# A routed layer on one core: paced gathers, a bf16 inversion of the routing, and pair sums on two engines

**Trace summary.** How to read it: one execution, slowest core, us unless ns; L and a number is a source line. 1 busy time by engine, 2 the same in 40 slices (tenths; PEclk the granted TensorE clock), 3 DMA queues, 4 the chain that set the end, 5 groups by cost and what they waited for, 6 DMA issues and landing times.

```text
span 153.2 us, 2179 instructions
## 1 busy us (share of the span) xinstructions
PE 119.4 (78%) x682; PEld 102.2 (67%) x682; DVE 69.8 (46%) x202; ACT 63.4 (41%) x156; POOL 50.9 (33%) x75
## 2 busy tenths in 40 slices
PE   7699997989789979993921999999999999910000
PEld 7488896868689979972720878888888888700000
DVE  0559785986817797182011333433322212210981
ACT  4346983454710000354003456656575453500271
POOL 2009993670000001787772000025254354340000
PEclk9999999999955696899598579999999999995555
DMA  4899999902320000233332000000211112117724
GB/s 124 194 369 409 381 348 348 295 15 81 121 76 0 0 0 0 75 103 103 103 103 68 0 0 4 0 34 34 73 36 68 68 39 71 68 68 258 290 101 173
DMA packets 10633, 18.00 MB, mean 118 GB/s; under 512 B 1205, under 2 KB 7550, under 8 KB 10366
## 3 DMA queue, kind: packets, MB, share of 16 engines
q1 hardware_dynamic: 9086, 13.67, 26.2%
q0 software_dynamic: 1536, 4.20, 8.5%
HBM read 13.67 MB, written 4.19 MB: 117 GB/s over the span
## 4 chain that ended last, share of the span: by engine, by line
PE 52%; DVE 11%; issue 10%; DMA 9%; POOL 8%; ACT 5%; SPq 3%; ACTq 0%; POOLq 0%; DVEq 0%
PE ps L1089 16%; PE ps L1077 15%; PE ps L1087 5%; DMA wq<-in_w_q_t 5%; PE ps L913 3%; PE ps L1041 3%; DMA gT_hi<-pair_rows 2%; PE ps L1060 2%; PE ps L981 2%; POOL x L358 2%; DVE acc L876 2%; DVE stats L881 2%; POOL x L357 2%; DMA pair_rows<-kv,scatter_i 2%; SPq L292 2%
## 5 line engine op out<-in xcount | busy, mean ns | idle before, releaser
L530 ACT ACTIVATE g<-ps,b_step 128x128 f32<-128x128 f32 x46 | 14.4, 364 | 36.2 <-PE ps L1077 23.5
L397 POOL DMA_INDIRECT pair_rows<-kv,scatter_i x16 | 15.6, 972 | 39.4 <-DVE kv L862 39.4
L1077 PEld LDWEIGHTS ps<-early,w_now 128*128 128x128 f32 x184 | 25.3, 201 | 4.3 <-issue 2.8
L1077 PE MATMUL ps<-early,w_now 128*128 (+1 forms) x184 | 25.9, 287 | 2.5 <-issue 2.4
L1089 PE MATMUL ps<-wres,g 128*128 x92 | 27.8, 428 | 0.0
L862 DVE SCALAR_TENSOR_TENSOR kv<-ps,w_step,kv 128x256 f32 x23 | 11.1, 483 | 34.0 <-PE ps L1089 33.2
L1089 PEld LDWEIGHTS ps<-wres,g 128*128 128x128 f32 x92 | 16.8, 203 | 4.7 <-issue 0.7
L913 PE MATMUL ps<-ones 128*128 128x128 f32 x102 | 18.2, 355 | 1.0 <-POOL ones L337 1.0
L546 ACT COPY w_now<-wres 128x512 f32 x23 | 14.0, 617 | 11.1 <-issue 11.1
L913 PEld LDWEIGHTS ps<-ones 128*128 128x128 f32 x102 | 17.3, 265 | 1.3 <-POOL ones L337 1.0
L390 POOL DMA_INDIRECT gT_hi<-x_rows,gather_i x8 | 8.5, 1063 | 28.2 <-DVE gather_i L816 26.1
(11 more groups left out here) (157 smaller groups left out, 194.7 us busy)
## 6 DMA issues: line engine op xcount, KB each, us to landing
wres<-in_expert_w SPq DMA_DIRECT2D x8, 512.0 KB, 9.6
early<-in_x_t SPq DMA_DIRECT2D x4, 256.0 KB, 6.0
acc<-in_x_tok SPq DMA_DIRECT2D x1, 1024.0 KB, 9.0
rT<-in_rope_t SPq DMA_DIRECT2D x1, 1024.0 KB, 10.3
...
```

What stands on the lines that cost most here:

```text
L397: g_.indirect_dma_start(out=pair_rows[:, :], out_offset=bass.IndirectOffsetOnAxis(ap=scatter_i[:, i:i + 1], axis=0), in_=y_acc[:, i * D:(i ...
L530: a.activation(g[:, s % 2, m, :], two(H_BANK, s)[:, tile(m)], ACT.Gelu, bias=b1_step[:, s, m:m + 1]).then_inc(g_ok, 1)
L1077: last = nc.tensor.matmul(two(H_BANK, s)[:, tile(m)], w1_now[:, s % W1_SLOTS, k, tile(m)], x[:, tile(k)], start=k == 0, stop=k == KD - 1)
```

**Timings so far.**

| What | us |
|---|---|
| median of 3 runs (153.67 to 154.86) | 154.54 |
| the profiled execution, as timed | 154.99 |
| its span in the trace | 153.2 |
| TensorE busy, share of span | 119.4, 78% |
| VectorE busy | 69.8, 46% |
| ScalarE busy | 63.4, 41% |
| GpSimd busy | 50.9, 33% |

**Reference program.**

```python
def _L0_ffn_ref(hidden_states, gate_w, fc1_w, fc1_b, fc2_w, fc2_b, alpha):
    x = hidden_states.reshape(-1, H)
    probs = jax.nn.softmax(x @ gate_w, axis=-1)
    gate_score, gate_idx = jax.lax.top_k(probs, TOP_K)
    gate_score = gate_score / jnp.sum(gate_score, axis=-1, keepdims=True)
    onehot = jax.nn.one_hot(gate_idx, NUM_EXPERTS, dtype=x.dtype)
    combine = jnp.einsum('tk,tke->te', gate_score, onehot) * alpha[None, :]
    h = jnp.einsum('th,ehi->eti', x, fc1_w) + fc1_b[:, None, :]
    h = jax.nn.gelu(h, approximate=False)
    y = jnp.einsum('eti,eih->eth', h, fc2_w) + fc2_b[:, None, :]
    out = jnp.einsum('eth,te->th', y, combine)
...
x = _layernorm(x + _L0_attn_ref(x, ...), axis=-1)
x = _layernorm(x + _L0_ffn_ref(x, ...), axis=-1)
```

**Patch.**

1. **Gathers.** GpSimd issues the first four gathers as before; gather i from the fifth on waits for `xs_ok` to reach i-2, that is for slot tile i-3 to be copied out by VectorE.
2. **Inversion.** `lane_hot` becomes bf16 in a buffer of its own. Instead of number and weight, three small numbers that bf16 holds exactly (lane, tile, choice) are inverted first, in 48 columns; products and indicators alternate by groups of four. The weight is split into three bf16 parts and inverted by sixteen further products, later, between the first transposes and the first fc1; VectorE adds the three parts.
3. **Order on VectorE.** The plan moves behind `gather_i`; the first x_evict moves ahead of the bias preparation, the third ahead of the register loads.
4. **ScalarE.** The load of the Gelu table moves behind the last two copies of transposes; its 23 register loads are split, 3 before the first weight copies and 20 behind.
5. **Warm-up.** WARM_ROUTE becomes (7, 8, 8, 4); twelve products are added after the loop.
6. **Tail.** Eight loads of one token tile each. For odd tiles TensorE sums the two rows in PSUM by two products with the identity; VectorE sums the even tiles; statistics and normalisation read PSUM for odd tiles.

The diff, cut to its core:

```diff
+GATHERED_FIRST = 4
+
+WARM_TAIL = 12
...
-WARM_ROUTE = (10, 12, 4, 14)
+WARM_ROUTE = (7, 8, 8, 4)
...
-        lane_hot = rT[:].rearrange("p a s -> p (a s)").rearrange("p (i c) -> p i c", i=2 * T)
...
+        SUM_BANK = (0, 1, 2, 3)
+
+        def summed(t):
+
+            return ps[:, SUM_BANK[t // 2], 0:D] if t % 2 else acc[:, t, :]
...
             sp.wait_ge(scattered, 16 * TS)
-            for j in range(T // 2):
-                sp.dma_start(g_flat(j // 2)[:, (j % 2) * 4 * D:(j % 2 + 1) * 4 * D],
+            for t in range(T):
+                sp.dma_start(g_flat(t // 4)[:, (t % 4) * 2 * D:(t % 4 + 1) * 2 * D],
                              pair_rows.rearrange("(p t k) d -> p (t k d)", t=T, k=2)
-                             [:, j * 4 * D:(j + 1) * 4 * D]).then_inc(l_pair[j], 16)
+                             [:, t * 2 * D:(t + 1) * 2 * D]).then_inc(l_pair[t], 16)
...
+                if i >= GATHERED_FIRST:
+                    pool.wait_ge(xs_ok, i - GATHERED_FIRST + 2)
                 gather(i)
+            pool.wait_ge(scatter_ok, 1)
...
-            a.activation(table_unused[:, 0:1], eps[:], ACT.Gelu)
             x1_across(4)
             x1_across(6)
+            a.activation(table_unused[:, 0:1], eps[:], ACT.Gelu)
...
-            e_off = loaded(ACT_ENGINE, w_off, (E - 1) * D, "counts of E - 1 comparisons")
+            e_off = loaded(ACT_ENGINE, w_off, (E - 1) * D, "counts of E - 1 comparisons", 0, W1_SLOTS)
...
+            e_off += loaded(ACT_ENGINE, w_off, (E - 1) * D, "counts of E - 1 comparisons", W1_SLOTS, STEPS)
...
-            dve.wait_ge(th_ok, 1)
-            v.tensor_scalar(wt[:, 0, :], th[:], 0.5, 0.5, ALU.mult, ALU.add)
-            step(v.tensor_scalar(wt[:, 1, :], th[:], -0.5, 0.5, ALU.mult, ALU.add))
-            dve.wait_ge(ids_ok, 1)
-            step(v.tensor_tensor(values[:, :, 1], wt[:].rearrange("p k t -> p (k t)"), alp_of[:], ALU.mult))
...
-            v.tensor_tensor(tile_val[:], tile_hot[:].unsqueeze(2).to_broadcast([P, 2 * T, 2, TS]),
-                            values[:].unsqueeze(3).to_broadcast([P, 2 * T, 2, TS]), ALU.mult).then_inc(tile_val_ok, 1)
+            dve.wait_ge(ids_ok, 3)
             for i in range(0, 2 * T, 4):
+                v.tensor_tensor(tile_id[:, i:i + 4, :, :], tile_hot[:, i:i + 4, :].unsqueeze(2).to_broadcast([P, 4, 3, TS]),
+                                ids[:, i:i + 4, :].unsqueeze(3).to_broadcast([P, 4, 3, TS]), ALU.mult).then_inc(tile_id_ok, 1)
                 v.tensor_tensor(lane_hot[:, i:i + 4, :], lane.unsqueeze(1).to_broadcast([P, 4, P]),
                                 lane_of[:, i:i + 4].unsqueeze(2).to_broadcast([P, 4, P]),
                                 ALU.is_equal).then_inc(hot_ok, 1)
 
+            dve.wait_ge(th_ok, 1)
+            v.tensor_scalar(wt[:, 0, :], th[:], 0.5, 0.5, ALU.mult, ALU.add)
+            v.tensor_scalar(wt[:, 1, :], th[:], -0.5, 0.5, ALU.mult, ALU.add).then_inc(w_side, 1)
+
+            dve.wait_ge(inv_mm, 1)
+            lane_ps, tile_ps, choice_ps = (ps[:, INV_BANK, c * TS:(c + 1) * TS] for c in range(3))
+            v.tensor_scalar(slot_lane[:], lane_ps, float(T), None, ALU.mult).then_inc(route, 1)
+            steps[0] += 1
+            dve.wait_ge(route, steps[0])
+            v.tensor_tensor(gather_i[:], slot_lane[:], tile_ps, ALU.add).then_inc(idx_ok, 1)
...
-            dve.wait_ge(inv_mm, 1)
-            step(v.tensor_copy(scatter_i[:], ps[:, INV_BANK, 0:TS]))
-            v.tensor_scalar(gather_i[:], scatter_i[:], 1, None, ALU.logical_shift_right).then_inc(idx_ok, 1)
             v.tensor_scalar(y_off[:], tau_s[:], float(D), None, ALU.mult).then_inc(y_off_ok, 1)
-            step(v.tensor_scalar(odd_i[:], scatter_i[:], 1, None, ALU.bitwise_and))
-            v.tensor_scalar(first[:], odd_i[:], -1.0, 1.0, ALU.mult, ALU.add).then_inc(first_ok, 1)
+            v.tensor_scalar(first[:], choice_ps, -1.0, 1.0, ALU.mult, ALU.add).then_inc(first_ok, 1)
+            dve.wait_ge(idx_ok, 1)
+            v.scalar_tensor_tensor(out=scatter_i[:], in0=gather_i[:], scalar=2.0, in1=choice_ps,
+                                   op0=ALU.mult, op1=ALU.add).then_inc(scatter_ok, 1)
+
+            sides = [1]
+
+            def w_step_of(ins):
+                sides[0] += 1
+                ins.then_inc(w_side, 1)
+                dve.wait_ge(w_side, sides[0])
+
+            dve.wait_ge(w_side, 1)
+            w_step_of(v.tensor_tensor(w_of[:], wt[:].rearrange("p k t -> p (k t)"), alp_of[:], ALU.mult))
+            w_step_of(v.tensor_copy(w_parts[:, :, 0], w_of[:]))
+            w_step_of(v.tensor_tensor(w_rest[:, 0, :], w_of[:], w_parts[:, :, 0], ALU.subtract))
+            w_step_of(v.tensor_copy(w_parts[:, :, 1], w_rest[:, 0, :]))
+            w_step_of(v.tensor_tensor(w_rest[:, 1, :], w_rest[:, 0, :], w_parts[:, :, 1], ALU.subtract))
+            w_step_of(v.tensor_copy(w_parts[:, :, 2], w_rest[:, 1, :]))
+            v.tensor_tensor(tile_w[:], tile_hot[:].unsqueeze(2).to_broadcast([P, 2 * T, 3, TS]),
+                            w_parts[:].unsqueeze(3).to_broadcast([P, 2 * T, 3, TS]), ALU.mult).then_inc(tile_w_ok, 1)
+
             v.tensor_scalar(pick_b2[:], eps_s[0:BIAS_ROWS, :], row_e[0:BIAS_ROWS, :], None,
                             ALU.is_equal).then_inc(pick_ok, 1)
+            def x_evict(i):
+
+                dve.wait_ge(xs_mm, i + 1)
+                v.tensor_copy(xs[:, i * D:(i + 1) * D], two(XS_BANK, i)).then_inc(xs_ok, 1)
+
+            x_evict(0)
             plan_step(v.tensor_tensor(eps_hot[:], eps_s[:].unsqueeze(2).to_broadcast([P, STEPS, E]),
                                       expert_no.unsqueeze(1).to_broadcast([P, STEPS, E]), ALU.is_equal))
             plan_step(v.tensor_tensor(b1_part[:], eps_hot[:].unsqueeze(2).to_broadcast([P, STEPS, KD, E]),
                                       b1.rearrange("p e k -> p k e").unsqueeze(1).to_broadcast([P, STEPS, KD, E]),
                                       ALU.mult))
             v.reduce_sum(b1_step[:], b1_part[:], axis=AX_X).then_inc(b1_ok, 1)
-            v.tensor_copy(w_slot[:], ps[:, INV_BANK, TS:2 * TS])
-
-            def x_evict(i):
-
-                dve.wait_ge(xs_mm, i + 1)
-                v.tensor_copy(xs[:, i * D:(i + 1) * D], two(XS_BANK, i)).then_inc(xs_ok, 1)
-
-            x_evict(0)
             x_evict(1)
+            dve.wait_ge(w_mm, 1)
+            w_high, w_mid, w_low = (ps[:, W_BANK, c * TS:(c + 1) * TS] for c in range(3))
+            plan_step(v.tensor_copy(w_slot[:, 0, :], w_high))
+            plan_step(v.tensor_tensor(w_slot[:, 1, :], w_slot[:, 0, :], w_mid, ALU.add))
+            plan_step(v.tensor_tensor(w_slot[:, 0, :], w_slot[:, 1, :], w_low, ALU.add))
...
+            x_evict(2)
...
-                dve.wait_ge(l_pair[j], 16)
-                for t in (2 * j, 2 * j + 1):
-                    v.tensor_tensor(acc[:, t, :], pair(t, 0), pair(t, 1), ALU.add).then_inc(sum2_ok, 1)
+                dve.wait_ge(l_pair[2 * j], 16)
+                v.tensor_tensor(acc[:, 2 * j, :], pair(2 * j, 0), pair(2 * j, 1), ALU.add).then_inc(sum2_ok, 1)
 
             def last_stats(j):
-                for t in (2 * j, 2 * j + 1):
-                    dve.wait_ge(sum2_ok, t + 1)
-                    v.bn_stats(stats[:, t, :], acc[:, t, :]).then_inc(stats2_ok, 1)
+                dve.wait_ge(sum2_ok, j + 1)
+                v.bn_stats(stats[:, 2 * j, :], summed(2 * j)).then_inc(stats2_ok, 1)
+                dve.wait_ge(sum_mm, j + 1)
+                v.bn_stats(stats[:, 2 * j + 1, :], summed(2 * j + 1)).then_inc(stats2_ok, 1)
...
-            pe.wait_ge(tile_val_ok, 1)
             for i in range(2 * T):
+                pe.wait_ge(tile_id_ok, i // 4 + 1)
                 pe.wait_ge(hot_ok, i // 4 + 1)
-                last = nc.tensor.matmul(ps[:, INV_BANK, 0:2 * TS], lane_hot[:, i, :],
-                                        tile_val[:, i, :, :].rearrange("p a j -> p (a j)"),
+                last = nc.tensor.matmul(ps[:, INV_BANK, 0:3 * TS], lane_hot[:, i, :],
+                                        tile_id[:, i, :, :].rearrange("p a j -> p (a j)"),
...
+            pe.wait_ge(tile_w_ok, 1)
+            for i in range(2 * T):
+                last = nc.tensor.matmul(ps[:, W_BANK, 0:3 * TS], lane_hot[:, i, :],
+                                        tile_w[:, i, :, :].rearrange("p a j -> p (a j)"),
+                                        start=i == 0, stop=i == 2 * T - 1)
+            last.then_inc(w_mm, 1)
...
+            stay_warm(WARM_TAIL, WARM_BANK)
+            pe.wait_ge(xs_ok, TS)
+            for t in range(1, T, 2):
+                pe.wait_ge(l_pair[t], 16)
+                nc.tensor.matmul(summed(t), ident[:], pair(t, 0), start=True, stop=False)
+                nc.tensor.matmul(summed(t), ident[:], pair(t, 1), start=False, stop=True).then_inc(sum_mm, 1)
```

(17 more changed lines are left out.)

48 lines of the change are left out of this document (29 added, 19 removed).

**Outcome.** Faster: a run takes 8.3% less time than it did.

The changed kernel takes 141.94 us (median of 4, 141.41 to 143.95); the kernel before took 154.7 beside it (153.67 to 155.13). The ratio is 0.917, interval 0.910 to 0.924: 8.3% faster. Forecast were 143.3, range 140.7 to 150.

A forecast was written before the change was run, and what follows sets the result against it. The loss was put at the loop's start, where back-to-back gathers delay TensorE's done signals; the later loop is TensorE-bound. Profiled 154.99 - 12.0 (fc1 of step 5 earlier) + 0.3 (tail) = 143.3 us; range 140.7 to 150.

The forecast's parts named there:

- The stall: Start of the step loop: TensorE's done signals come late while sixteen gathers issue; 10.7 us lost, taken as removed by spacing.
- Rival 1: Half the stall stays because gathers 6 to 9 are released in a bunch: 4.3 us cost, 147.6 us total; chance 0.10.
- Rival 2: Signals late for another reason, such as first execution of this code; total 151.9 us; chance 0.06.
- rival 3: Each gather in flight holds TensorE's signals, however spaced: 1.9 us each for twelve, 166 us total; chance 0.05.
- Start of the loop: First transposes at 62.8 instead of 65.03, then 9.8 us to fc1 of step 3; fc1 of step 5 12.0 earlier.
- half step at low clock: Allowance in the early loop for TensorE at half clock, moving fc1 of step 5 from 77.6 to 78.4 us.
- Scatters behind gathers: On GpSimd's queue scatters stand behind waiting gathers; three late ones are caught up before the last, cost 0.
- ScalarE's split loads: Register loads, three ahead of the copies and twenty behind, end before the first Gelu: cost 0, uncovered 2 us.
- moved table load: Router gates: ScalarE's table load moves behind both copies, removing the wait of tile 4's gates; gain 0.69 us.
- Tail: After the loop: two TensorE sums cold, then warm, taken as +0.3 us; all four cold would give +1.9.
- The bytes stay: Tail loads: still 2 MB, at 269 GB/s mean until 145.5 us.
- rival 4: The eight smaller tail loads serialise, 1.33 us apart; the end moves by 3.4, total 146.4 us; chance 0.05.

The follow-up runs named there:

- back-to-back run: The changed kernel with the wait for a copied tile ahead of gathers 4 to 15 taken out, so all sixteen issue back to back: 154.44 us.

**Why the prediction was right, and where it was not.**

The time and its cause were right; the sum hit within 1% by luck in part, because three terms missed in both directions.

*The stall.* The reason held: undone, 9.5 us come back; done alone, 8.7 come off. The price of 10.7 was too high: its 18.13 takes one end from the chain and one from the timeline (17.96 by the timeline alone), and it counts in the steps at half clock behind the third copy's wait, which stay without the stall (71.98 to 81.09 in the kernel with the spacing alone, 1.7 above three steps). Rival 1 (half stays) fell, though its bunch of gathers did form: three in a row delay one Gelu by 0.5, hidden. Rival 2 (other reason, first execution) fell with the back-to-back run, rival 3 (each gather in flight) with the prompt Gelus beside spaced gathers.

*Start of the loop.* Foreseen were 9.8 us from the first transposes to fc1 of step 3; 9.4 were taken (59.94 to 69.30). The half step at low clock (0.8) that I added did not come. Scatters behind gathers, ScalarE's split loads: 0, as said.

*Router.* Here the step that failed is the gates, 0.69 forecast for the moved table load and 2.7 measured (7.9 to 5.2, first gate to logits). The load was priced as a wait alone; with the clock falling about as early it is worth 1.0 to 1.6. The other 1.1 to 1.7 is that the clock fell behind the gates in this execution and inside them in the kernel before, which the prediction did not consider and which is not shown to come with the change. A further 0.6 is the earlier first gate, chance. After `chosen` the terms held: from base_part (47.06) to gather_i written (54.34) 7.3 us, foreseen 49.55 to 56.6, 7.05. At half clock the first transposes came at 62.82 in one trace, where 62.8 was forecast.

*Tail.* +0.3 forecast, +2.4 measured, +2.5 by undoing it. Two steps failed. "The bytes stay", at the rate of before: they do, but halved loads run at 273 GB/s for 339 at first, 1.8 us. That was rival 4, to which I gave 0.05 because four loads in flight would keep the queue full; the DMA engines were full (0.93) and slower all the same. Its own price, 3.4, was too high. The advice for large transfers that I quoted there from the Trainium skill (DMA: Bandwidth & Descriptors, "Measured"), given there for transfers that GpSimd issues, agrees in direction with these 1.8 us. And the sums were cold for three tiles, not two: a gap of 1.39 us for tile 3 came between, and the clock was at 0.50 until 132; sums in a row did warm it in the end (0.59 a product pair at 132.83). In this trace each burst began cold (1.19 and 1.22 for a product pair), as the Trainium skill (TensorE: Matmul & The Clock Gate, "HAM oscillation") says of bursts behind a wait that re-throttles the array. In the second trace of the same kernel the first sum, behind a wait as long, began at full clock:

```profile
127.19 0.67 PE L1171 MATMUL ps<-gT_hi,ident 128*128 128x256 f32 x2 [4.50 <-DMA gT_hi<-pair_rows]
```

That its tail is longer all the same (21.9) is tile 3, which landed 11.3 us behind the last fc2. The sums on TensorE cost 0.7 (21.2 for 20.5, both with tile 3 at 10.6).
